# Softmax weights divided by their sums ahead of the transposes, in a local attention pipelined by a table of steps

## The chip, the core and the metric

The kernel runs on one core of a Trainium2 chip. Its engines have a queue of instructions each: PE (TensorE, matrix products and transposes, with PEld for the loading of its weights), DVE (VectorE), ACT (ScalarE), POOL (GpSimd) and SP (which issues most DMAs). They wait for one another by semaphores. The metric is the device time of one execution in microseconds (us); three executions of the kernel before took 692.07 us in the median (691.81 to 693.94).

## The reference

Two blocks are computed, each of them the input plus an attention branch plus a feed-forward branch. The first block is gated linear attention and a mixture of experts; the second is linear attention beside a branch of two layers of windowed attention. Only that last branch is touched. For one of its two layers, on 2 sequences of 1024 tokens (the kernel's four "b" of 512 tokens, taken in two pairs), with 8 heads of 64 and windows of 64 tokens that look at themselves and the window before:

```
q, k, v = split(shift_token(x) @ wqkv)         # 128 -> 3 x 512
q, k    = rotary(l2norm(q) * qs, l2norm(k) * ksc)
sim     = where(mask, -max, 8 q . k)           # 64 queries x 128 keys a window
attn    = softmax(sim)                         # exp(sim - max) / sum
x       = x + (attn @ v) @ wo
h       = layernorm(shift_token(x)) @ w1 + b1
x       = x + (h[:half] * gelu(h[half:])) @ w2 + b2
```

All numbers are f32.

## The kernel before, in words

The program has two parts. The first (about 0 to 250 us) holds the first block and isn't touched. The second is a software pipeline. Its unit is a tile of 128 tokens (two windows) of one layer, 32 tiles in all, numbered by tile_number. A tile's operations are cut into stages, and the table STEPS says for each engine which stages stand in a step and how many steps behind the first one each lies: ("exps", 2) in step s is the exps of tile s - 2. make_plan goes through the steps, and writes for each engine the stages of the table in the table's order. Beside them stand other stages at the marks "early", "mid" and "late" of single steps: the linear attention at its start, and after the last tile of each pair and layer the token shift, the layernorm, the two products of the feed-forward part and the transposes of the next state. These come LAST steps behind their pair's last tile. Most steps have nothing or little at the marks; here they are called light steps. In the last steps there is no new tile to begin with.

A tile goes through the pipeline so. PE projects q and k (project_qk), ACT copies them out of PSUM (raw, L920), squares them, and DVE and POOL rotate and normalise them (rotate1, rotate2, rotate, sums, inverse_norms, scale). PE transposes q and k (transpose_qk), ACT copies (qk_moved). PE computes the scores of both windows: 128 partitions (queries) by 8 heads by 128 keys. DVE subtracts each row's maximum (less_max, L1352 and L1356). ACT takes the exponential of 128x1024 in one instruction (exps, L950). PE transposes the eight 128x128 blocks of them (transpose_probs, L1504), ACT copies these (probs_moved, L957), and PE multiplies them with the values (weigh_values, L1749): here the transposed exponentials of one head and window are the stationary operand and the values with a column of ones the moving one (65 columns). So each head's output comes with the sum of its exponentials in its 65th column, in two PSUM banks. DVE takes the reciprocals of these sums out of PSUM and multiplies (normalise, L1363 and L1365). PE transposes the result (transpose_out, four times 128x128), ACT copies (out_moved, L962), PE projects (project_out, L1769), and DVE adds to x (updated, L1370).

PSUM has eight banks, which stages share: the banks of the transposed probabilities, 4 and 5, are also those of the transposed q and k. free(bank) makes PE wait for whoever reads the bank.

Of the kernel before, what the change touches and what calls it, by code (L numbers as in the profile page):

```python
# [9 lines left out]
ALU = mybir.AluOpType  # L10
ACT = mybir.ActivationFunctionType
# [40 lines left out]
def shape_constants(np):  # L52
# [47 lines left out]
STEPS = {  # L100
    "PE": (("project_qk", 0), ("transpose_probs", 3), ("early", 0), ("scores", 2), ("transpose_out", 4), ("project_v", 0),
           ("weigh_values", 3), ("transpose_qk", 1), ("project_out", 4)),
    "ACT": (("raw", 0), ("probs_moved", 3), ("early", 0), ("squares", 0), ("out_moved", 4), ("values", 0), ("exps", 2), ("qk_moved", 1)),
    "DVE": (("rotate", 1), ("rotate1", 0), ("early", 0), ("less_max", 2), ("mid", 0), ("sums", 0), ("normalise", 3), ("updated", 4)),
    "POOL": (("inverse_norms", 1), ("early", 0), ("scale", 1), ("rotate2", 0)),
    "SP": (("values_before", 0), ("early", 0)),
}
LAST = 4

# [205 lines left out]
def build(nc, A, out):  # L315
    with ExitStack() as ctx:
# [74 lines left out]
        rn = sb("rn", [P, 2, 16])  # L391
        mx = sb("mx", [P, 2, H1])
        rsi = sb("rsi", [P, 2, H1])
        NA = 36064
# [63 lines left out]
        vb = slots(V_AT + 2080, U, H1 * DV)  # L458
        on = slots(V_AT + 3120, U, 512)
        assert V_AT + 3120 + 1024 <= 2 * LANE  # L460

# [96 lines left out]
        PT_done = sem("PT_done"); PT_ready = sem("PT_ready"); av_done = sem("av_done")  # L558
        o_normed = sem("o_normed"); oT_done = sem("oT_done"); oT_ready = sem("oT_ready")
        wo_done = sem("wo_done"); y_updated = sem("y_updated")  # L560
# [85 lines left out]

        QK, SCORE, PB, OB = (0, 1), (2, 3), (4, 5), (6, 7)
        V_BANK, Q_BANK, K_BANK, OT_BANK, WO_BANK = 1, 4, 5, 0, 2

# [59 lines left out]
        with nc.Block() as block:  # L709
# [177 lines left out]
            def _(act):  # L887
# [60 lines left out]
                def exps(b, l, t):  # L948
                    act.wait_ge(below_max, tile_number(b, l, t) + 1)
                    a.activation(probs[:, b % 2], probs[:, b % 2], ACT.Exp).then_inc(exp_done, 1)  # L950

# [8 lines left out]
                def out_moved(b, l, t):  # L960
                    act.wait_ge(oT_done, tile_number(b, l, t) + 1)
                    a.activation(oT[:, b % 2], ps[:, OT_BANK, :], ACT.Copy).then_inc(oT_ready, 1)  # L962

# [118 lines left out]
            def _(dve):  # L1082
# [276 lines left out]
                def normalise(b, l, t):  # L1359
                    k, m = tile_number(b, l, t), b % 2  # L1360
                    dve.wait_ge(av_done, k + 1)
                    o = ps[:, OB[0]:OB[1] + 1, 0:HP * DV].rearrange("p i (j d) -> p i j d", d=DV)
                    step(v.reciprocal(rsi[:, m].rearrange("p (i j) -> p i j", i=2), o[:, :, :, D1]))  # L1363
                    settle()
                    v.tensor_tensor(on[:, m].rearrange("p (j i d) -> p i j d", i=2, d=D1), o[:, :, :, 0:D1],  # L1365
                                    bc(rsi[:, m].rearrange("p (i j) -> p i j", i=2), 3, D1), ALU.mult).then_inc(o_normed, 1)

# [132 lines left out]
            def _(pe):  # L1500
# [227 lines left out]
                def transpose_probs(b, l, t):  # L1728
                    k = tile_number(b, l, t)
                    pe.wait_ge(exp_done, k + 1)  # L1730
                    free(*PB)
                    for i in range(H1):
                        last = transpose(cols(ps[:, PB[i // HP], :], i % HP), cols(probs[:, b % 2], i))
                    last.then_inc(PT_done, 1)
                    for bank in PB:
                        read[bank] = (PT_ready, k + 1)

                def weigh_values(b, l, t):
# [3 lines left out]
                    pe.wait_ge(*values_landed(b, l, t))  # L1742
                    free(*OB)
                    for h in range(H1):
                        i, j = head_bank(h)
                        for w in range(2):
                            vals = (v_own(b, t) if w else vb[:, b % U])[:, h * DV:(h + 1) * DV]
                            at = (i * HP + j) * P + w * W
                            last = mm(ps[w * W:(w + 1) * W, OB[i], j * DV:(j + 1) * DV], probsT[:, b % 2, at:at + W], vals,  # L1749
                                      start=True, stop=True)  # L1750
                    last.then_inc(av_done, 1)
                    for bank in OB:
                        read[bank] = (o_normed, k + 1)

                def transpose_out(b, l, t):
                    k = tile_number(b, l, t)
                    pe.wait_ge(o_normed, k + 1)
                    free(OT_BANK)
                    for c in range(HP):
                        last = transpose(cols(ps[:, OT_BANK, :], c), cols(on[:, b % 2], c))  # L1760
                    last.then_inc(oT_done, 1)
                    read[OT_BANK] = (oT_ready, k + 1)

# [10 lines left out]
                for name, i, *rest in plan["PE"]:  # L1774
# [105 lines left out]
                    if name == "weigh_values":  # L1880
                        weigh_values(i, *rest)
                    if name == "transpose_out":
                        transpose_out(i, *rest)
                    if name == "project_out":
# [90 lines left out]
```

## Time and profile before

| | before |
| --- | --- |
| median of three runs | 692.07 us |
| profiled execution, its own time | 694.0 us |
| span of it in the trace | 692.2 us |
| PE, PEld busy | 596.4 (86%), 451.9 (65%) |
| DVE busy | 457.8 (66%) |
| ACT busy | 378.7 (55%) |
| POOL busy | 381.1 (55%) |

A busy share is an average over parts with different limits. In this trace the time is to be read by steps: the copy L920 stands once in each step, so the distance between two of its starts is the length of a step. An idle time with a releaser stands in brackets behind a row: the engine had nothing to do for so long, and the operation named there ended the wait.

### The profile page before, as it was taken

What the parts mean: (1) busy time and instruction counts of PE and PEld (TensorE: products, weight loads), DVE (VectorE), ACT (ScalarE), POOL (GpSimd) and SP (SyncE); (2) the same over time, 40 slices, a digit from 0 to 9 for tenths busy, and PEclk for the clock granted to TensorE, in tenths of its full rate; (3) what the DMA queues carried; (4) which work ended last, traced back from release to release, by engine and by line L of the source; (5) the groups of instructions that cost most, each with busy time, mean ns of one, the idle gap of its engine ahead of it and who ended that gap; (6) DMA issues with size and microseconds to landing.
All of it is one profiled execution on the core that took longest, in us unless ns stands there. A gap on an engine that the chain in (4) does not pass through costs nothing. (4 is left out here: it accounts for less than half of the span.)

```text
span 692.2 us, 13705 instructions
## 1 busy us (share of the span) xinstructions
PE 596.4 (86%) x5096; PEld 451.9 (65%) x5096; DVE 457.8 (66%) x928; ACT 378.7 (55%) x690; POOL 381.1 (55%) x250
## 2 busy tenths in 40 slices
PE   3548888996998788679999999999999999997867
PEld 3347777886897546456776657667666666575654
DVE  5845586163398513798898976789857889673253
ACT  4225755467655134267776665666737667545231
POOL 4483037001773664579999854887836897460010
PEclk9958999999999779899999999999999999999999
DMA  9945358566694100001111100001101001011001
GB/s 281 304 129 165 108 163 248 161 181 203 174 260 126 42 27 9 9 16 33 32 25 25 33 16 16 18 16 34 32 1 33 17 18 32 16 25 40 1 0 31
DMA packets 41148, 53.62 MB, mean 77 GB/s; under 512 B 5061, under 2 KB 29434, under 8 KB 41082
## 3 DMA queue, kind: packets, MB, share of 16 engines
q1 hardware_dynamic: 39034, 48.54, 25.1%
q0 software_dynamic: 2048, 4.20, 1.9%
q8 instruction: 42, 0.69, 0.4%
q14 instruction: 24, 0.20, 0.1%
HBM read 36.09 MB, written 9.18 MB: 65 GB/s over the span
## 5 line engine op out<-in xcount | busy, mean ns | idle before, releaser
L1504 PE MATMUL ps<-cst,arena 128*128 128x128 f32 x782 | 121.2, 287 | 53.1 <-DVE arena L1198 10.5
L1504 PEld LDWEIGHTS ps<-cst,arena 128*128 128x128 f32 x782 | 91.7, 146 | 83.9 <-issue 36.4
L825 POOL TENSOR_TENSOR rn<-ssq,cst 128x16 f32<-128x16 f32 x32 | 94.8, 2964 | 61.3 <-DVE ssq L1346 60.0
L832 POOL TENSOR_TENSOR arena<-arena,rn 128x1024 f32<-128x1024 f32 x32 | 72.2, 2258 | 33.7 <-DVE arena L1337 31.0
L819 POOL TENSOR_TENSOR arena<-arena,tabs 128x512 f32<-128x512 f32 x64 | 88.2, 1398 | 3.3 <-ACT arena L920 3.3
L785 POOL TENSOR_TENSOR arena<-arena 128x1152 f32<-128x1152 f32 x16 | 34.7, 2193 | 81.3 <-DVE arena L1198 49.8
L1681 PE MATMUL ps<-wqkv,arena 128*128 128x512 f32 x128 | 62.6, 612 | 4.9 <-ACT arena L908 2.6
L1328 DVE TENSOR_TENSOR arena<-arena,tabs 128x1024 f32<-128x1024 f32 x32 | 45.1, 1411 | 27.4 <-ACT arena L920 27.3
L920 ACT ACTIVATE arena<-ps 128x1024 f32<-128x1024 f32 x32 | 32.8, 1025 | 53.8 <-PE ps L1681 53.6
L990 ACT ACTIVATE arena<-ps,arena 128x128 f32<-128x128 f32 x184 | 52.3, 369 | 9.9 <-PE ps L1649 9.5
L1657 PE MATMUL ps<-arena 128*128 128x128 f32 x368 | 51.2, 284 | 2.6 <-ACT arena L996 2.4
L768 POOL TENSOR_TENSOR rstd<-ve,cst 128x4 f32<-128x4 f32 (+1 forms) x16 | 21.7, 1381 | 57.3 <-DVE ve L1106 57.2
L1649 PE MATMUL ps<-arena 128*128 128x128 f32 x368 | 50.6, 282 | 1.8 <-ACT arena L897 0.9
L1352 DVE TENSOR_REDUCE mx<-ps 128x8 f32<-128x1024 f32 x32 | 39.1, 1223 | 15.6 <-PE ps L1721 14.5
L1649 PEld LDWEIGHTS ps<-arena 128*128 128x128 f32 x368 | 46.4, 197 | 4.5 <-ACT arena L984 1.2
L950 ACT ACTIVATE arena<-arena 128x1024 f32<-128x1024 f32 x32 | 33.9, 1058 | 28.1 <-DVE arena L1356 28.0
L1657 PEld LDWEIGHTS ps<-arena 128*128 128x128 f32 x368 | 46.8, 199 | 3.6 <-ACT arena L990 3.1
L1749 PEld LDWEIGHTS ps<-arena 128*64 128x64 f32 x1024 | 32.5, 137 | 24.8 <-issue 23.9
L795 POOL DMA_INDIRECT slot_rows<-arena,slot x32 | 32.0, 1001 | 27.5 <-DVE slot L1302 18.3
L984 ACT ACTIVATE arena<-ps,arena 128x128 f32<-128x128 f32 x46 | 20.9, 455 | 42.9 <-PE ps L1504 27.9
L1222 DVE TENSOR_TENSOR arena<-ps,arena 128x576 f32<-128x576 f32 x32 | 24.2, 755 | 30.6 <-PE ps L1599 30.6
L1344 DVE TENSOR_REDUCE ssq<-arena 128x16 f32<-128x1024 f32 x32 | 38.7, 1210 | 5.5 <-ACT arena L927 5.5
(190 smaller groups left out, 1294.6 us busy)
## 6 DMA issues: line engine op xcount, KB each, us to landing
arena<-in_pack SPq DMA_DIRECT2D x46, 515.0 KB, 3.9
arena<-arena SPq DMA_DIRECT2D x56, 130.0 KB, 2.3
slot_rows<-arena SPq DMA_DIRECT2D x2, 1472.0 KB, 11.5
arena<-slot_rows SPq DMA_DIRECT2D x46, 64.0 KB
out_rows<-arena SPq DMA_DIRECT2D x46, 64.0 KB, 3.6
wqkv<-in_L_ffn_wqkv SPq DMA_DIRECT2D x1, 1536.0 KB
x<-in_x SPq DMA_DIRECT2D x4, 256.0 KB, 4.6
out<-x SPq DMA_DIRECT2D x4, 256.0 KB, 2.6
```

Source lines behind the costliest of these rows:

```text
L785: g.tensor_tensor(kv_of(u, t), bc(k, 1, D0 + 1), bc(v, 3, D0), ALU.mult).then_inc(kv_ready, 1)
L819: last = g.tensor_tensor(o[:, :, :, a:a + HD], q[:, :, :, c:c + HD], bc(tabs[:, l, 1, t, :, a:a + HD], 2, H1), ALU.mult)
L825: g.tensor_tensor(rn[:, b % 2], ssq[:, b % 2], mhalf, ALU.pow).then_inc(rn_ready, 1)
L832: g.tensor_tensor(qk, qk, bc(rn[:, b % 2], 2, D1), ALU.mult).then_inc(rotated, 1)
L990: last = a.activation(cols(hidT[:, i % 2], c), cols(ps[:, h_bank(i)], c), ACT.Gelu, bias=pack_parts(i)[3][:, c:c + 1])
L1328: step(v.tensor_tensor(front["t1"][:, s].rearrange("p (q h d) -> p q h d", q=2, h=H1), front["qn"][:, s].rearrange("p (q h d) -> p q h d", ...
L1344: step(v.reduce_sum(ssq[:, s], squared.rearrange("p (g d) -> p g d", d=D1), AX_X))
L1352: step(v.tensor_reduce(mx[:, m], s, AX_X, ALU.max))
L1504: return nc.tensor.transpose(dst, src, ident)
L1649: last = mm(cols(ps[:, h_bank(j)], c), cols(pack_parts(j)[0], c), xsT[:, j % 2], start=True, stop=True)
L1657: last = mm(ps[:, Y_BANK, 0:P], cols(hidT[:, j % 2], c), cols(pack_parts(j)[1], c), start=(c == 0), stop=(c == FC - 1))
L1681: last = mm(ps[:, QK[c], :], tiles(hT, b, t), wqkv[:, l, c * 512:(c + 1) * 512], start=True, stop=True)
```

## The change

The exponentials are taken head by head, in eight instructions of 128 columns, and each also writes the sum of what it computed (accum_out) into a new small tile, wsum. normalise no longer works on the output but on the exponentials: it waits for exps, takes the reciprocals of wsum (128x8) and multiplies the 128x1024 exponentials in place. transpose_probs waits for that. weigh_values swaps its operands: the values (64 columns, without the ones) are stationary and the transposed weights move, so that the output comes out transposed, all of it in one bank, the even and the odd heads in different halves of the partitions. transpose_out, its bank and the tile that normalise wrote are gone; out_moved copies that bank, and project_out and updated stand one step nearer to the tile's start. LAST is 3 instead of 4, so the stages behind a pair's last tile come one step earlier.

In the built program, PE's queue of one light step (names: ps is PSUM, arena and the w's are SBUF, out<-in) read before:

```order
L1681 MATMUL ps<-wqkv,arena 128x512 x2
L1504 MATMUL ps<-cst,arena 128x128 x8
L1704 MATMUL ps<-bandb,identb 128x512 x2
L1721 MATMUL ps<-arena 64x128 x16
L1504 MATMUL ps<-cst,arena 128x128 x4
L1687 MATMUL ps<-wqkv,arena 128x512
L1749 MATMUL ps<-arena 64x65 x16
L1504 MATMUL ps<-cst,arena 128x128 x8
L1769 MATMUL ps<-wo,arena 128x128 x4
```

and reads now:

```order
L1686 MATMUL ps<-wqkv,arena 128x512 x2
L1509 MATMUL ps<-cst,arena 128x128 x8
L1709 MATMUL ps<-bandb,identb 128x512 x2
L1726 MATMUL ps<-arena 64x128 x16
L1692 MATMUL ps<-wqkv,arena 128x512
L1755 MATMUL ps<-arena 64x64 x16
L1509 MATMUL ps<-cst,arena 128x128 x8
L1765 MATMUL ps<-wo,arena 128x128 x4
```

The four transposes of the output are gone; those of the probabilities keep their place ahead of the next tile's scores.

DVE's queue of a light step before, from the sum of the rotation on:

```order
L1337 TENSOR_TENSOR arena<-arena 128x1024
L1328 TENSOR_TENSOR arena<-arena,tabs 128x1024
L1352 TENSOR_REDUCE mx<-ps 128x8
L1356 TENSOR_TENSOR arena<-ps,mx 128x1024
L1344 TENSOR_REDUCE ssq<-arena 128x16
L1346 TENSOR_SCALAR ssq<-ssq 128x16
L1363 RECIPROCAL rsi<-ps 128x8
L1365 TENSOR_TENSOR arena<-ps,rsi 128x2x4x64
L1370 TENSOR_TENSOR xn<-xn,ps 128x128
```

and now:

```order
L1368 RECIPROCAL rsi<-wsum 128x8
L1371 TENSOR_TENSOR arena<-arena,rsi 128x1024
L1343 TENSOR_TENSOR arena<-arena 128x1024
L1334 TENSOR_TENSOR arena<-arena,tabs 128x1024
L1358 TENSOR_REDUCE mx<-ps 128x8
L1362 TENSOR_TENSOR arena<-ps,mx 128x1024
L1350 TENSOR_REDUCE ssq<-arena 128x16
L1352 TENSOR_SCALAR ssq<-ssq 128x16
L1375 TENSOR_TENSOR xn<-xn,ps 128x128
```

Reciprocal and product of normalise moved from behind the sums to the head of the step, and the product is over 1024 columns instead of 512.

ACT's queue of a light step now:

```order
L920 ACTIVATE arena<-ps 128x1024
L963 ACTIVATE arena<-ps 128x1024
L927 ACTIVATE arena<-arena 128x1024
L937 ACTIVATE arena<-ps 128x8x64
L968 ACTIVATE arena<-ps 128x512
L955 ACTIVATE arena,wsum<-arena 128x128 x8
L943 ACTIVATE arena<-ps 128x512
L946 ACTIVATE arena<-ps 128x4x128
```

Before, the output's copy (L962, 128x512) stood ahead of the values' (L937), and the exps were one instruction of 128x1024.

The core of the diff (names that only went and the new tile's line are left out):

```diff
-    "ACT": (("raw", 0), ("probs_moved", 3), ("early", 0), ("squares", 0), ("out_moved", 4), ("values", 0), ("exps", 2), ("qk_moved", 1)),
+    "ACT": (("raw", 0), ("probs_moved", 3), ("early", 0), ("squares", 0), ("values", 0), ("out_moved", 3), ("exps", 2), ("qk_moved", 1)),
...
-LAST = 4
+LAST = 3
...
-        QK, SCORE, PB, OB = (0, 1), (2, 3), (4, 5), (6, 7)
-        V_BANK, Q_BANK, K_BANK, OT_BANK, WO_BANK = 1, 4, 5, 0, 2
+        QK, SCORE, PB, OB = (0, 1), (2, 3), (4, 5), 6
+        V_BANK, Q_BANK, K_BANK, WO_BANK = 1, 4, 5, 2
...
                 def exps(b, l, t):
-                    act.wait_ge(below_max, tile_number(b, l, t) + 1)
-                    a.activation(probs[:, b % 2], probs[:, b % 2], ACT.Exp).then_inc(exp_done, 1)
+                    k, m = tile_number(b, l, t), b % 2
+                    act.wait_ge(below_max, k + 1)
+                    if k >= 2:
+                        act.wait_ge(probs_normed, k - 1)
+                    for i in range(H1):
+                        of_head = cols(probs[:, m], i)
+                        last = a.activation(of_head, of_head, ACT.Exp, accum_out=wsum[:, m, i:i + 1])
+                    last.then_inc(exp_done, 1)
...
                 def out_moved(b, l, t):
-                    act.wait_ge(oT_done, tile_number(b, l, t) + 1)
-                    a.activation(oT[:, b % 2], ps[:, OT_BANK, :], ACT.Copy).then_inc(oT_ready, 1)
+                    act.wait_ge(av_done, tile_number(b, l, t) + 1)
+                    a.activation(oT[:, b % 2], ps[:, OB, :], ACT.Copy).then_inc(oT_ready, 1)
...
                 def normalise(b, l, t):
                     k, m = tile_number(b, l, t), b % 2
-                    dve.wait_ge(av_done, k + 1)
-                    o = ps[:, OB[0]:OB[1] + 1, 0:HP * DV].rearrange("p i (j d) -> p i j d", d=DV)
-                    step(v.reciprocal(rsi[:, m].rearrange("p (i j) -> p i j", i=2), o[:, :, :, D1]))
+                    dve.wait_ge(exp_done, k + 1)
+                    step(v.reciprocal(rsi[:, m], wsum[:, m]))
                     settle()
-                    v.tensor_tensor(on[:, m].rearrange("p (j i d) -> p i j d", i=2, d=D1), o[:, :, :, 0:D1],
-                                    bc(rsi[:, m].rearrange("p (i j) -> p i j", i=2), 3, D1), ALU.mult).then_inc(o_normed, 1)
+                    weights = probs[:, m].rearrange("p (h j) -> p h j", j=P)
+                    v.tensor_tensor(weights, weights, bc(rsi[:, m], 2, P), ALU.mult).then_inc(probs_normed, 1)
...
                 def transpose_probs(b, l, t):
                     k = tile_number(b, l, t)
-                    pe.wait_ge(exp_done, k + 1)
+                    pe.wait_ge(probs_normed, k + 1)
...
-                            vals = (v_own(b, t) if w else vb[:, b % U])[:, h * DV:(h + 1) * DV]
+                            vals = (v_own(b, t) if w else vb[:, b % U])[:, h * DV:h * DV + D1]
                             at = (i * HP + j) * P + w * W
-                            last = mm(ps[w * W:(w + 1) * W, OB[i], j * DV:(j + 1) * DV], probsT[:, b % 2, at:at + W], vals,
+                            last = mm(ps[i * D1:(i + 1) * D1, OB, j * P + w * W:j * P + (w + 1) * W], vals, probsT[:, b % 2, at:at + W],
                                       start=True, stop=True)
```

## Rows read from the trace of the kernel before

**Rows 1.** Timeline of the copy L920: start us, us, engine, line [idle before <-releaser]
```profile
453.36 1.02 ACT L920 ACTIVATE arena<-ps 128x1024 f32<-128x1024 f32 x1 [0.97 <-PE ps L1681]
461.87 1.02 ACT L920 ACTIVATE arena<-ps 128x1024 f32<-128x1024 f32 x1 [1.51 <-PE ps L1681]
...
492.68 1.02 ACT L920 ACTIVATE arena<-ps 128x1024 f32<-128x1024 f32 x1 [0.94 <-PE ps L1681]
...
511.48 1.02 ACT L920 ACTIVATE arena<-ps 128x1024 f32<-128x1024 f32 x1 [1.89 <-PE ps L1681]
...
527.77 1.02 ACT L920 ACTIVATE arena<-ps 128x1024 f32<-128x1024 f32 x1 [0.92 <-PE ps L1681]
```

**Rows 2.** Windows, a drain step: length, PE PEld DVE ACT POOL busy (x), PEclk, DMA, GB/s
```profile
617.00:624.36 7.36, 6.35 (x95) 5.14 (x95) 5.31 (x8) 3.65 (x5) 6.01 (x6) 1.00 0.26 65
```

**Rows 3.** Timeline of all engines, the drain step from 624.36 on
```profile
624.36 1.06 PE L1504 MATMUL ps<-cst,arena 128*128 128x128 f32 x8 [0.93 <-ACT arena L946]
...
626.96 1.23 DVE L1352 TENSOR_REDUCE mx<-ps 128x8 f32<-128x1024 f32 x1 [3.20 <-PE ps L1721]
627.40 1.15 PE L1749 MATMUL ps<-arena 128*64 128x65 f32 x32
...
629.54 1.06 ACT L950 ACTIVATE arena<-arena 128x1024 f32<-128x1024 f32 x1 [1.44 <-DVE arena L1356]
```

**Rows 4.** Timeline of DVE, the second and third steps with normalising work
```profile
478.10 1.25 DVE L1111 TENSOR_SCALAR arena<-arena,mv,rstd 128x128 f32<-128x128 f32 x4
...
480.59 0.20 DVE L1363 RECIPROCAL rsi<-ps 128x8 f32<-128x8 f32 x1
...
481.44 0.28 DVE L1370 TENSOR_TENSOR xn<-xn,ps 128x128 f32<-128x128 f32 x1
...
483.02 1.23 DVE L1337 TENSOR_TENSOR arena<-arena 128x1024 f32<-128x1024 f32 x1
```

**Rows 5.** Timeline of all engines at the start of one light step
```profile
537.15 1.90 POOL L832 TENSOR_TENSOR arena<-arena,rn 128x1024 f32<-128x1024 f32 x1
537.34 2.80 DVE L1328 TENSOR_TENSOR arena<-arena,tabs 128x1024 f32<-128x1024 f32 x1 [1.14 <-ACT arena L920]
```

**Rows 6.** Timeline of PE behind the last attention steps
```profile
658.02 1.15 PE L1851 MATMUL ps<-arena 128*128 128x144 f32 x8
...
670.91 0.66 PE L1504 MATMUL ps<-cst,arena 128*128 128x128 f32 x4 [2.09 <-DVE arena L1111]
671.40 1.02 PE L1913 MATMUL ps<-arena,w 128*128 128x512 f32 x2
```

**Rows 7.** Timeline of ACT in the first part: four short instructions in a row
```profile
203.71 1.13 ACT L990 ACTIVATE arena<-ps,arena 128x128 f32<-128x128 f32 x4
```

**Rows 8.** Groups of ACT by form: busy us, mean ns | idle before
```profile
L977 ACT ACTIVATE wts<-wts 128x4 f32<-128x4 f32 x4 | 0.8, 206 | 6.2 <-DVE wts L1130 6.2
```

**Rows 9.** Timeline of PE, the shift products ahead of the scores
```profile
472.98 0.41 PE L1893 MATMUL ps<-xn,cst 128*128 128x64 f32 x2 [0.33 <-ACT arena L920]
...
473.93 0.59 PE L1704 MATMUL ps<-bandb,identb 128*128 128x512 bf16 x2
```

**Rows 10.** Timelines of ACT and PE, a step with the feed-forward part's second product
```profile
522.54 1.06 ACT L950 ACTIVATE arena<-arena 128x1024 f32<-128x1024 f32 x1
...
525.78 1.95 PE L1681 MATMUL ps<-wqkv,arena 128*128 128x512 f32 x4 [1.32 <-ACT arena L908]
```

**Rows 11.** Windows, a stretch of the start-up behind idle time of PE
```profile
302.50:306.00 3.50, 1.77 (x10) 1.73 (x9) 3.43 (x4) 1.41 (x2) 3.50 (x3) 0.68 0.34 76
```

**Rows 12.** Timeline of DVE and PE at the end of the hidden products
```profile
509.77 0.75 DVE L1485 SCALAR_TENSOR_TENSOR arena<-ps,colv,arena 85x512 f32<-85x512 f32 x1 [0.97 <-PE ps L1914]
...
511.28 1.04 PE L1504 MATMUL ps<-cst,arena 128*128 128x128 f32 x8
```

**Rows 13.** Timeline of POOL and DVE at the start of another step
```profile
491.62 2.90 POOL L825 TENSOR_TENSOR rn<-ssq,cst 128x16 f32<-128x16 f32 x1 [2.01 <-DVE ssq L1346]
...
492.49 1.22 DVE L1337 TENSOR_TENSOR arena<-arena 128x1024 f32<-128x1024 f32 x1
```

More of the change, by code:

```diff
@@ L100 @@
 STEPS = {
-    "PE": (("project_qk", 0), ("transpose_probs", 3), ("early", 0), ("scores", 2), ("transpose_out", 4), ("project_v", 0),
-           ("weigh_values", 3), ("transpose_qk", 1), ("project_out", 4)),
-    "ACT": (("raw", 0), ("probs_moved", 3), ("early", 0), ("squares", 0), ("out_moved", 4), ("values", 0), ("exps", 2), ("qk_moved", 1)),
-    "DVE": (("rotate", 1), ("rotate1", 0), ("early", 0), ("less_max", 2), ("mid", 0), ("sums", 0), ("normalise", 3), ("updated", 4)),
+    "PE": (("project_qk", 0), ("transpose_probs", 3), ("early", 0), ("scores", 2), ("project_v", 0), ("weigh_values", 3),
+           ("transpose_qk", 1), ("project_out", 3)),
+    "ACT": (("raw", 0), ("probs_moved", 3), ("early", 0), ("squares", 0), ("values", 0), ("out_moved", 3), ("exps", 2), ("qk_moved", 1)),
+    "DVE": (("normalise", 3), ("rotate", 1), ("rotate1", 0), ("early", 0), ("less_max", 2), ("mid", 0), ("sums", 0), ("updated", 3)),
     "POOL": (("inverse_norms", 1), ("early", 0), ("scale", 1), ("rotate2", 0)),
@@ L392, in build @@
         mx = sb("mx", [P, 2, H1])
+        wsum = sb("wsum", [P, 2, H1])
         rsi = sb("rsi", [P, 2, H1])
@@ L458, in build @@
         vb = slots(V_AT + 2080, U, H1 * DV)
-        on = slots(V_AT + 3120, U, 512)
-        assert V_AT + 3120 + 1024 <= 2 * LANE
+        assert V_AT + 3120 <= 2 * LANE
         hT, x1T = xhat, xnT
@@ L558, in build @@
         PT_done = sem("PT_done"); PT_ready = sem("PT_ready"); av_done = sem("av_done")
-        o_normed = sem("o_normed"); oT_done = sem("oT_done"); oT_ready = sem("oT_ready")
+        probs_normed = sem("probs_normed"); oT_ready = sem("oT_ready")
         wo_done = sem("wo_done"); y_updated = sem("y_updated")
@@ L1742, in weigh_values @@
                     pe.wait_ge(*values_landed(b, l, t))
-                    free(*OB)
+                    free(OB)
                     for h in range(H1):
@@ L1746, in weigh_values @@
                         for w in range(2):
-                            vals = (v_own(b, t) if w else vb[:, b % U])[:, h * DV:(h + 1) * DV]
+                            vals = (v_own(b, t) if w else vb[:, b % U])[:, h * DV:h * DV + D1]
                             at = (i * HP + j) * P + w * W
-                            last = mm(ps[w * W:(w + 1) * W, OB[i], j * DV:(j + 1) * DV], probsT[:, b % 2, at:at + W], vals,
+                            last = mm(ps[i * D1:(i + 1) * D1, OB, j * P + w * W:j * P + (w + 1) * W], vals, probsT[:, b % 2, at:at + W],
                                       start=True, stop=True)
                     last.then_inc(av_done, 1)
[L1752 to L1762, printed above, removed]
+                    read[OB] = (oT_ready, k + 1)
                 def project_out(b, l, t):
@@ L1881, in _ @@
                         weigh_values(i, *rest)
-                    if name == "transpose_out":
-                        transpose_out(i, *rest)
                     if name == "project_out":
```

## The prediction

> **What bounds the kernel now.** I read the page's busy shares first, then the second part of the span step by step. The reader is to see four things.
>
> First, the changed stages run in about 35 steps between 252 and 655 us, and the steps are of a few kinds, which the starts of the copy L920 (one per step) measure [rows 1]: a light step takes 461.87 - 453.36 = 8.51 us (there are ten such, and two more that carry another stage on PE), three steps with normalising work take 492.68 - 461.87 = 30.81 (three such sets), a step with the hidden products 18.80 (three), a step with the second product of the feed-forward part 16.29 (three). ScalarE waits for PE's projection ahead of each of these copies: in light steps PE is the bound.
>
> Second, when no new tiles come in, PE has gaps: the drain step of 617.00 to 624.36 took 7.36 us with 6.35 of PE busy, at full clock [rows 2]. What closes such a step is a ring through the softmax: transposes of the probabilities (PE), scores of the next tile (PE), less_max (DVE), exps (ScalarE), and again transposes. In that step transposes start at 624.36, less_max at 626.96, exps at 629.54 [rows 3]: 5.18 us from transposes to exps. The exps take 1.06, and the rest of 7.36 is the copies behind them, which free the transposes' banks. Light steps of 8.51 have 1.15 us of slack over this ring.
>
> Third, DVE has work of its own behind less_max in the steps with normalising [rows 4]; fourth, GpSimd can hold DVE up: L1328 took 2.80 while L832 ran, where others of its size take 1.2 [rows 5].
>
> **The change part by part.** On PE: four transposes less per tile, 671.40 - 670.91 = 0.49 us [rows 6]. A light step's PE work falls to 8.02. On ScalarE: one exps of 1.06 becomes eight of 128 columns, each with a sum. The built program has 256 ScalarE instructions that the code doesn't spell, one behind each of these ACTIVATEs (8 x 32), which writes the sum out. On DVE: reciprocal and product move from the end of a step (behind weigh_values, where nobody waited long) to the front of the next, between exps and transposes, and the product grows from 128x512 out of PSUM to 128x1024 with both inputs in SBUF.
>
> So normalise enters the ring. The new ring: 5.18, exps E, a hand-over of 0.05, the reciprocal 0.20 [rows 4], the product 1.23 as L1337 of the same size took [rows 4], another hand-over 0.05 (less_max is two passes of 1.23, so 626.96 + 2.46 = 629.42 against the exps' 629.54 leaves 0.12 for two of them [rows 3]). The copies behind exps now run beside normalise. T = 6.71 + E.
>
> The waits that this adds: the first transpose of probabilities waits for the product, and behind it in PE's queue stand scores, values and output; normalise waits for the exps at the head of DVE's queue, and behind it stand rotate (for which GpSimd's L832 waits), rotate1 and less_max. Rotate and rotate1 take 2 x 1.23 and PE's transposes and scores 2.60, so they end together, and DVE adds nothing to the ring unless it is held up. The one bank of weigh_values is read a step before it is written again, and the exps' new wait is for a product of two tiles back: both cost nothing while a step lasts 8 us.
>
> E is not in the trace. ACTIVATEs of 128x128 in a row took 1.13 for four [rows 7], 0.28 each; the shortest ACTIVATE (four columns) took 0.206 [rows 8], the nearest row to a write-out of one column. From below: the write-outs cost nothing, 8 x 0.28 = 2.26. From above: nothing overlaps, 8 x (0.31 + 0.206) = 4.1, with 0.31 for one ACTIVATE alone (0.206 for four columns and (1.06 - 0.206)/1020 for each of 124 more). I take 0.28 + 0.12 for each, 0.12 being a write-out of which somewhat less than half is hidden, as the ACTIVATEs' own pitch hides a part: E = 3.2, so T = 9.91.
>
> The sum, against the profiled execution (694.0, span 692.2; the median 692.07 is 1.9 lower):
> - Ten light steps, 9.91 for 8.51: +14.0. The two with another stage on PE at half: +1.4.
> - Sets of three. DVE's work W behind less_max now delays normalise: in the second step from 478.10 to 483.02 less the old normalise (480.59 to 481.44), 4.92 - 0.85 = 4.07 [rows 4]; in the first without L1111's 1.25, 2.82. Ring with W: 6.61 + max(E + 0.10, W), and 473.93 - 472.98 = 0.95 of shift products ahead of the scores in the first two [rows 9]. That is 10.86 + 11.63 + 9.91 = 32.40 for 30.81, +1.6, three times: +4.8.
> - Steps with the second product. PE's next projection waits there for a copy that stands behind exps on ScalarE (idle 1.32 at 525.78, behind exps of 522.54 [rows 10]): E's growth of 3.2 - 1.06 = 2.14 goes straight to the end, three times: +6.4. PE idles 3.5 us instead of 1.3, and where it idled long the granted clock was 0.68 over 3.50 us [rows 11], a loss of 1.1: in two of them a projection follows, +2.2.
> - Steps with hidden products. DVE's last product ends 510.52, the transposes start 511.28 [rows 12]; a normalise of 1.53 between them costs 0.77, the four transposes give 0.49: +0.3, three times +0.8.
> - Start-up: three exps before the steps are steady; between 0 and 6.4, I take +2.
> - Drain step: 9.91 for 7.36, +2.5.
> - The end. With one step less, the last pair's shift and normalising come a step earlier and no longer stand behind the linear part's last stages, 658.02 to 671.40 [rows 6]. Between 0 and 13.4 gained; half, as PE has work of its own there: -7.
> Together +27.1: 721.1 as profiled, 719 against the median.
>
> weigh_values: the weights of the array are now the values, 64 columns of probabilities move instead of 65, and two calls follow each other in the same column group. It took 1.15 for 32 passes [rows 3]. If passes in different groups still run side by side, nothing changes; if none do, 32 x 0.066 = 2.1, half of a 128-column pass (1.06/8 [rows 3]). The output copy, now ahead of exps on ScalarE, ends about when less_max does, so growth there would land on the ring. I take nothing, as every second pass still changes its group.
>
> GpSimd and DVE. L1328 was held up by L832 [rows 5]; both of its inputs lie in SBUF. But L1337, of the same kind, took 1.22 while L825 ran [rows 13]. After the change the product falls beside the next tile's L825, so I give it no lock. The Trainium skill says in "SBUF — State Buffer", section "Who interferes with whom", that a VectorE instruction with two SBUF inputs and a GpSimd instruction that reads SBUF exclude each other for the whole instruction. L832 agrees, L825 does not here (1.22 at 492.49). By the rule alone the product would lose up to 1.6 us in each step, the third rival's price.
>
> **The rivals.**
> 1. PE stays the bound. This needs E under 1.3, so that T is below 8.02. Then about 20 steps are 0.49 shorter, -10, and the end gives -7: 675. Against it: four such ACTIVATEs alone took 1.13 [rows 7]. This one is on the other side; it decides at E = 1.3.
> 2. ScalarE's short instructions overlap more than L990's. By the rows, 128 columns cost 0.107 above the fixed part; if half of 0.206 is hidden, 0.21 each and E = 1.7: T = 8.41. Then light steps -1, sets +1.8, second products +1.9 and clock +1, hidden +0.8, start +0.7, drain +1, end -7: 691, no change. For it: L990 reads a second operand, exps doesn't. Against it: the 256 write-outs. The Trainium skill's "ScalarE: Activation LUTs", section "What ACT_TABLE_LOAD costs", states 186 ns and 0.833 ns per column for an ACTIVATE with immediates, and 93 ns of overlap between neighbours; by that an estimate is 8 x 0.2 + 0.1 = 1.7 without write-outs. The row of 0.206 for four columns agrees with its fixed part.
> 3. Locks. The new order on DVE puts L1328 where L832 begins. Each such case costs 2.80 - 1.22 = 1.58; on the 18 light and normalising steps +28: 747. For it: the raw copy that L1328 waits for now follows longer exps. Against it: L1328 stands right behind the product that releases L832.
> 4. Unpaired passes in weigh_values: up to +0.95 on some 16 steps, +15: 734.
> 5. The clock. PE now waits about 1.9 us in each light step; 1.1 lost per step [rows 11], on 14 steps +15: 734. Against it: the drain step idled twice by about 1 us at clock 1.00 [rows 2].
>
> **How the numbers follow.** Forecast 52% (E from 2.26 to 4.1 moves about 20 steps by up to -0.94 and +0.9: 700 to 737; with the unknown end, up to 7 more on either side, its own range is 699 to 742, since both ends together are unlikely), rival 1 4%, rival 2 8%, rival 3 11%, rival 4 10%, rival 5 8%, and 7% for what I don't see, on both sides. The range 699 to 747 holds the forecast, rivals 4 and 5 and most of 3: 8 in 10. A measurement tells about 0.3% (2 us) from no change. Faster: rival 1 and half of the rest, 0.07. Same: rival 2, 0.08. Slower: 0.85.
>
> **What would show it.** Right: a light step of 9 to 11 us between raw copies; eight ACTIVATEs in 2.3 to 4 us; PE idle 1 to 3 us ahead of the probabilities' transposes, released by DVE's product; the product at 1.2; weigh_values at 1.15; steps with the second product 2 us longer. Wrong: light steps near 8.0 with PE gapless (rival 1), near 8.4 (rival 2), products or L1328 at 2.5 and more (rival 3), weigh_values at 1.7 and more (rival 4), transposes at 2 us (rival 5). The forecast falls if exps take under 1.8 us, since the ring then is no longer than the 8.51 of before.

## The result and the profile after

The changed kernel took 726.39 us in the median of four runs (721.28 to 726.98), the kernel before 691.94 beside it: recorded ratio 1.0443, 95% interval 1.0405 to 1.048. It is slower, by about 34 us between these two medians; their quotient is 1.050, while the recorded ratio, beside which the experiments' ratios are set, makes it 31 us. The prediction was 719 (699 to 747), slower. The profiled execution took 726.98, its span is 725.1, 32.9 more than before.

The page of the kernel after, its first two parts (busy us, share of the span, instructions):

```profile
span 725.1 us, 13927 instructions
...
PE 596.9 (82%) x4968; PEld 441.4 (61%) x4968; DVE 466.6 (64%) x928; ACT 420.1 (58%) x1170; POOL 385.1 (53%) x250
```

ScalarE works 41 us more than before. Its groups by form show why (the one exps of the kernel before took 1.06 for each of 32 tiles, 34 us):

```profile
L955 ACT ACTIVATE arena<-arena 128x128 f32<-128x128 f32 x256 | 75.0, 297 | 5.1 <-DVE arena L1362 5.0
L955 ACT ACTIVATION_READ_ACCUMULATOR arena<-arena 128x1 f32 x256 | 48.5, 189 | 0.0
```

The 256 instructions that the code doesn't spell are there, 0.189 us each. Now one light step, in the timeline of all engines (start us, us, engine, line; idle before and releaser in brackets). These lines answer to [rows 3]:

```profile
344.34 1.01 ACT L920 ACTIVATE arena<-ps 128x1024 f32<-128x1024 f32 x1
...
345.04 1.09 PE L1509 MATMUL ps<-cst,arena 128*128 128x128 f32 x8 [0.88 <-DVE arena L1371]
...
348.58 1.20 PE L1755 MATMUL ps<-arena 128*64 128x64 f32 x32
...
348.99 1.23 DVE L1362 TENSOR_TENSOR arena<-ps,mx 128x1024 f32<-128x1024 f32 x1
...
349.82 0.60 ACT L968 ACTIVATE arena<-ps 128x512 f32<-128x512 f32 x1 [0.53 <-PE ps L1755]
...
350.31 0.30 ACT L955 ACTIVATE arena<-arena 128x128 f32<-128x128 f32 x1
...
350.51 0.19 ACT L955 ACTIVATION_READ_ACCUMULATOR arena<-arena 128x1 f32 x1
350.60 0.30 ACT L955 ACTIVATE arena<-arena 128x128 f32<-128x128 f32 x1
...
351.63 2.90 POOL L825 TENSOR_TENSOR rn<-ssq,cst 128x16 f32<-128x16 f32 x1
...
352.55 0.19 ACT L955 ACTIVATION_READ_ACCUMULATOR arena<-arena 128x1 f32 x1
...
352.77 0.20 DVE L1368 RECIPROCAL rsi<-wsum 128x8 f32<-128x8 f32 x1 [0.75 <-ACT arena L955]
353.01 1.22 DVE L1371 TENSOR_TENSOR arena<-arena,rsi 128x1024 f32<-128x1024 f32 x1
...
353.60 1.01 ACT L920 ACTIVATE arena<-ps 128x1024 f32<-128x1024 f32 x1
...
354.29 1.09 PE L1509 MATMUL ps<-cst,arena 128*128 128x128 f32 x8 [0.87 <-DVE arena L1371]
```

The ring is seen whole. Transposes to exps 350.31 - 345.04 = 5.27; the exps, from 350.31 to the end of the last write-out at 352.74, 2.43; from there over reciprocal and product to the next transposes 1.55. Together 9.25, and the raw copies are 9.26 apart. PE waits 0.87 for DVE's product in each such step. Before, it was busy for all of two light steps (windows view: length, then PE, PEld, DVE, ACT, POOL busy, clock, DMA):

```profile
327.05:344.06 17.01, 17.01 (x202) 12.13 (x201) 14.80 (x19) 12.22 (x16) 16.50 (x9) 1.00 0.15 34
```

The output's copy ends at 350.42 and less_max at 350.22: the tie on ScalarE that the prediction named.

Where the 32.9 us went, from the starts of L920 and, behind the last one, of the transposes (sums over the steps of a kind):

| piece | before | after | more | predicted |
| --- | --- | --- | --- | --- |
| up to the first tile (not touched) | 251.9 | 253.7 | +1.9 | 0 |
| start-up, five steps | 66.7 | 72.4 | +5.7 | +2 |
| 12 light steps | 103.8 | 111.3 | +7.6 | +15.4 |
| three sets with normalising | 92.5 | 99.4 | +6.9 | +4.8 |
| three steps with hidden products | 56.4 | 57.4 | +1.0 | +0.8 |
| three steps with the second product | 46.0 | 56.1 | +10.1 | +8.6 |
| drain step, and the rest to the linear part | 13.6 | 18.6 | +5.0 | +2.5 |
| from the linear part on | 61.6 | 55.7 | -5.9 | -7 |

The pieces come to 32.3; 0.6 more lies in the change from L920 to the transposes as the mark. One of the 12 light steps after is the first one without a new tile. The untouched part isn't told apart from scatter: in the traces of the experiments the first tile's copy started anywhere from 249.9 to 256.4.

### The profile page after: what moved, and what is told of

Its sections match the earlier page's. It is cut to its first block, busy times and chain, and to the rows that moved or that the text cites. A ratio compares the mean times of both kernels' runs of the same rounds, so it can differ in the third digit from the quotient of the medians.

```text
span 725.1 us, 13927 instructions
## 1 busy us (share of the span) xinstructions
PE 596.9 (82%) x4968; PEld 441.4 (61%) x4968; DVE 466.6 (64%) x928; ACT 420.1 (58%) x1170; POOL 385.1 (53%) x250
## 4 chain that ended last, share of the span: by engine, by line
PE 54%; DVE 21%; ACT 13%; issue 7%; DMA 2%; POOL 2%; SPq 0%; DVEq 0%; ACTq 0%; POOLq 0%
PE ps L1509 8%; ACT arena L955 7%; PE ps L1726 5%; DVE arena L1371 5%; PE ps L1662 4%; PE ps L1654 4%; PE ps L1755 4%; PE ps L1692 3%; PE ps L1920 3%; PE ps L1907 3%; PE ps L1908 3%; PE ps L1604 3%; PE ps L1709 2%; POOL slot_rows L795 2%; DVE mx L1358 2%
## 5 line engine op out<-in xcount | busy, mean ns | idle before, releaser
L1509 PE MATMUL ps<-cst,arena 128*128 128x128 f32 x654 | 104.0, 294 | 80.1 <-DVE arena L1371 36.5
L1509 PEld LDWEIGHTS ps<-cst,arena 128*128 128x128 f32 x654 | 77.7, 149 | 114.0 <-DVE arena L1371 59.2
L825 POOL TENSOR_TENSOR rn<-ssq,cst 128x16 f32<-128x16 f32 x32 | 93.8, 2931 | 61.7 <-DVE ssq L1352 60.2
L832 POOL TENSOR_TENSOR arena<-arena,rn 128x1024 f32<-128x1024 f32 x32 | 80.7, 2521 | 54.0 <-DVE arena L1343 53.2
L819 POOL TENSOR_TENSOR arena<-arena,tabs 128x512 f32<-128x512 f32 x64 | 84.2, 1334 | 4.9 <-ACT arena L920 4.9
L955 ACT ACTIVATE arena<-arena 128x128 f32<-128x128 f32 x256 | 75.0, 297 | 5.1 <-DVE arena L1362 5.0
L996 ACT ACTIVATE arena<-ps,arena 128x128 f32<-128x128 f32 x184 | 52.5, 370 | 11.5 <-PE ps L1654 11.0
L963 ACT ACTIVATE arena<-ps 128x1024 f32<-128x1024 f32 x32 | 32.8, 1024 | 31.9 <-PE ps L1509 31.8
L1334 DVE TENSOR_TENSOR arena<-arena,tabs 128x1024 f32<-128x1024 f32 x32 | 39.9, 1247 | 15.1 <-ACT arena L920 15.1
L920 ACT ACTIVATE arena<-ps 128x1024 f32<-128x1024 f32 x32 | 32.6, 1018 | 29.0 <-PE ps L1686 29.0
L955 ACT ACTIVATION_READ_ACCUMULATOR arena<-arena 128x1 f32 x256 | 48.5, 189 | 0.0
L937 ACT ACTIVATE arena<-ps 128x512 f32<-128x512 f32 x32 | 19.1, 598 | 46.1 <-PE ps L1692 46.1
```

What stands on the lines that cost most here:

```text
L819: last = g.tensor_tensor(o[:, :, :, a:a + HD], q[:, :, :, c:c + HD], bc(tabs[:, l, 1, t, :, a:a + HD], 2, H1), ALU.mult)
L825: g.tensor_tensor(rn[:, b % 2], ssq[:, b % 2], mhalf, ALU.pow).then_inc(rn_ready, 1)
L832: g.tensor_tensor(qk, qk, bc(rn[:, b % 2], 2, D1), ALU.mult).then_inc(rotated, 1)
L955: last = a.activation(of_head, of_head, ACT.Exp, accum_out=wsum[:, m, i:i + 1])
L996: last = a.activation(cols(hidT[:, i % 2], c), cols(ps[:, h_bank(i)], c), ACT.Gelu, bias=pack_parts(i)[3][:, c:c + 1])
L1509: return nc.tensor.transpose(dst, src, ident)
```

## The experiments

All ratios are to the kernel before on the same chip. There it took 695 to 697 us in the median, so times are compared by the ratio and by the steps of the traces. Lengths of steps are distances between starts of L920 (L921 in three kernels).

**One exps instruction again.** In the changed kernel:

```diff
-                    for i in range(H1):
-                        of_head = cols(probs[:, m], i)
-                        last = a.activation(of_head, of_head, ACT.Exp, accum_out=wsum[:, m, i:i + 1])
-                    last.then_inc(exp_done, 1)
+                    a.activation(probs[:, m], probs[:, m], ACT.Exp).then_inc(exp_done, 1)
```

> The changed kernel with the exponentials in one instruction of 1024 columns again and no sums: normalise divides by ones, so the output is not normalised; all waits and places stay. Theory (the ring through the softmax, of which the eight short exps are the larger part): the ring falls from 9.25 to 9.25 - 2.43 + 1.06 = 7.9 us, PE becomes the bound, light steps take about 8.0, in all about 698 us. Rival (the product with two SBUF inputs and the wait at the head of DVE's queue are what costs): light steps stay at 8.9 or more, 718 us or more.

Measured: 705.78 us, ratio 1.0127 (1.0053 to 1.0202). Light steps fell from 9.26 to 8.41, so the eight exps are the larger part, but not to 8.0. The trace shows another wait that binds:

```profile
342.79 1.06 PE L1765 MATMUL ps<-wo,arena 128*128 128x128 f32 x8
...
343.88 0.29 DVE L1375 TENSOR_TENSOR xn<-xn,ps 128x128 f32<-128x128 f32 x1
...
344.09 0.20 DVE L1368 RECIPROCAL rsi<-wsum 128x8 f32<-128x8 f32 x1
...
344.32 1.22 DVE L1371 TENSOR_TENSOR arena<-arena,rsi 128x1024 f32<-128x1024 f32 x1
...
345.60 1.09 PE L1509 MATMUL ps<-cst,arena 128*128 128x128 f32 x8
```

normalise stands at the head of DVE's step, right behind updated (L1375) of the step before, and updated waits for PE's output projection (L1765, which ends at 343.85), the last of the same tile's chain over weigh_values and the output's copy. That is a second ring, 8.41 from transposes to transposes (337.19 to 345.60), which the first one had covered.

**Eight exps without sums.** The same loop, with `accum_out` left out.

> The changed kernel with eight exps but without the sums' write-outs: normalise divides by ones, so the output is not normalised. Theory A (the write-outs are hidden, the pitch of 0.292 is that of a short ACTIVATE): eight exps still take 2.3 to 2.4 us, light steps 9.2, 724 us. Theory B (each write-out holds the next ACTIVATE up by about 0.09): pitch 0.2, eight in 1.7 us, light steps 8.5, about 710 us.

Measured: 710.03 us, ratio 1.0197 (1.0152 to 1.0243), theory B:

```profile
356.31 1.69 ACT L955 ACTIVATE arena<-arena 128x128 f32<-128x128 f32 x8
```

Eight follow each other at 0.20 us, 1.69 in all, and light steps are 8.52, which is the ring's other 6.82 and 1.69. With the sums the pitch was 350.60 - 350.31 = 0.29: a write-out of 0.189 delays the next ACTIVATE by 0.09. The row of L990 [rows 7] from which the prediction took 0.28 was of ACTIVATEs out of PSUM with a second operand. What made them dearer is most likely the operand: L990 takes 0.369 in the mean, L996, out of PSUM without one, 0.294. Here the Trainium skill, "ScalarE: Activation LUTs", section "What ACT_TABLE_LOAD costs", is borne out: the estimate by it, 186 ns + 128 x 0.833 less 93 of overlap, is 0.20.

**No division.** normalise left out, the transposes wait for exp_done.

> The changed kernel without normalise: eight exps with sums stay, the transposes wait for the exps, the weights are not divided. Theory (ring): the 1.55 us of normalise go, but the transposes then wait for the copies of the next tile's q and k, which stand behind the exps on ScalarE and free the same banks (1.2): the ring is 5.27 + 2.43 + 1.2 = 8.9, light steps 8.9, about 719 us. Rival (normalise's place is the whole cost): light steps 8.0, about 698 us.

Measured: 706.75 us, ratio 1.0157 (1.0111 to 1.0203). Light steps are 8.79, near the ring's 8.9, and the wait is the one expected, for the copy that frees the banks:

```profile
356.67 0.30 ACT L953 ACTIVATE arena<-arena 128x128 f32<-128x128 f32 x1
...
357.44 0.58 ACT L946 ACTIVATE arena<-ps 128x512 f32<-128x512 f32 x1
...
358.17 1.06 PE L1503 MATMUL ps<-cst,arena 128*128 128x128 f32 x8 [0.43 <-ACT arena L946]
```

The total is 12 us less than I expected, since the steps with normalising went back to 30.4 (from 32.8) and one start-up step from 16.4 to 13.1. So the division costs less in the light steps than outside them.

**The exps alone, in the kernel before.** Its one ACTIVATE replaced by the loop of eight with sums that nobody reads.

> The kernel before with nothing changed but its exps: eight instructions of 128 columns with sums that nobody reads. Theory (ring): 5.18 + 2.43 + 1.12 = 8.7 us instead of 7.36, only 0.2 above PE's 8.51, so light steps of 8.7; the steps with the second product grow by 1.4 each, the drain steps by 1.4: about 702 us, so that the exps alone cost less than a third of the change. Rival (the exps are the change's whole cost wherever they stand): 720 us or more.

Measured: 715.78 us, ratio 1.0291 (1.0244 to 1.0338): much nearer to the rival, about 20 us and not 10. From exps to exps the light steps were 8.74, as expected, and 9.90 in others. The trace of two neighbours:

```profile
337.50 1.90 POOL L833 TENSOR_TENSOR arena<-arena,rn 128x1024 f32<-128x1024 f32 x1
...
337.68 2.80 DVE L1333 TENSOR_TENSOR arena<-arena,tabs 128x1024 f32<-128x1024 f32 x1 [1.14 <-ACT arena L921]
...
340.40 1.21 DVE L1357 TENSOR_REDUCE mx<-ps 128x8 f32<-128x1024 f32 x1
...
342.98 0.31 ACT L954 ACTIVATE arena<-arena 128x128 f32<-128x128 f32 x1 [1.73 <-DVE arena L1361]
...
347.33 1.23 DVE L1333 TENSOR_TENSOR arena<-arena,tabs 128x1024 f32<-128x1024 f32 x1 [0.88 <-ACT arena L921]
...
351.71 0.31 ACT L954 ACTIVATE arena<-arena 128x128 f32<-128x128 f32 x1 [0.57 <-DVE arena L1361]
```

Behind longer exps the raw copy (L921) comes late, DVE waits for it, GpSimd's L833 begins in the meantime, and DVE's rotate1 (L1333) is held up to 2.80; less_max stands behind it. Four light steps and two with normalising show that; in the kernel before it is two light steps [rows 5]. In the changed kernel it occurs once (2.11, at the first light step), since normalise keeps DVE busy until the raw copy is done (L1334 takes 1.25 in the mean). So what I had as rival 3 is a cost of late exps, where nothing stands between. It is not the whole miss: of the 18.1 us by which this trace is longer than that of the kernel before, light steps and sets with normalising make 6.5, the steps with the second product 5.7, the drain 4.6 (its step took 10.37 for 7.36, with the granted clock at 0.83 from 629.00 to 639.00) and the start-up 2.1.

**normalise ahead of updated, with one exps.** In DVE's table:

```diff
-    "DVE": (("normalise", 3), ("rotate", 1), ("rotate1", 0), ("early", 0), ("less_max", 2), ("mid", 0), ("sums", 0), ("updated", 3)),
+    "DVE": (("rotate", 1), ("rotate1", 0), ("early", 0), ("less_max", 2), ("mid", 0), ("sums", 0), ("normalise", 2), ("updated", 3)),
```

> The one-exp kernel (no sums, output not normalised), with normalise moved in DVE's table from the head of the next step to the place behind sums and ahead of updated. In the one-exp run the light steps were 8.41, not the 8.0 that I expected, and its trace shows normalise right behind updated, which waits for PE's output projection. Theory (a second ring: transposes, weigh_values, the output's copy, projection, updated, normalise): with normalise ahead of updated the ring opens, light steps 8.0, the steps with normalising shrink as their statistics now stand behind normalise; about 695 us. Rival (DVE is simply full): light steps stay at 8.4.

Measured: 698.78 us, ratio 1.0042 (1.0022 to 1.0061). Light steps of 8.16 and 8.25; the windows view shows PE full:

```profile
331.00:347.00 16.00, 16.00 (x192) 11.12 (x191) 15.33 (x19) 12.03 (x16) 15.49 (x9) 1.00 0.16 36
```

So the second ring was real, and opened by this move. With one exps and normalise in this place the division adds 0.018 to the ratio of the swap alone (below), not the 0.027 of its place at the head. PE's floor after the swap is 8.16, not the 8.02 that I took: the values' projection now follows the scores directly and takes 1.06 to the next product, where behind the four transposes it took 0.95, and weigh_values takes 1.13 instead of 1.09.

**The same move in the whole changed kernel.**

> The changed kernel, whole, with the same one move of normalise ahead of updated. Theory: light steps stay at 9.26, as the ring through the eight exps is longer than the second ring; of the three steps with normalising, the second and third shrink from 11.3 to 10.2 or so, since DVE's statistics no longer delay normalise, about 3 x 2.5 us, and the step with hidden products by 0.5: about 717 us. Rival (DVE's order doesn't matter there, the copies and locks do): 724 or more.

Measured: 721.48 us, ratio 1.0402 (1.0339 to 1.0466), not to be told from the changed kernel's 1.0443. Light steps stayed at 9.26, as expected, but the second and third step with normalising are 11.79 and 11.40, no shorter than 11.34 and 11.30. A window over these two steps:

```profile
379.03:402.21 23.18, 19.32 (x206) 13.06 (x206) 22.70 (x46) 16.81 (x50) 17.66 (x11) 1.00 0.11 25
```

DVE is busy 22.70 of 23.18. Its sum of work seems to count there and not its order, which no run separates further; the statistics moved from one side of normalise to the other. In that sum L1117 took 2.10 and 2.43, beside GpSimd's L819, instead of the 1.25 that its like took in [rows 4].

**The ring in halves.** In the kernel of the last run, less_max's subtraction, exps, normalise and the transposes signal and wait by halves of four heads. Of exps and normalise:

```diff
+                        if i % HP == 0:
+                            act.wait_ge(below_max, 2 * k + 1 + i // HP)
...
+                        if i % HP == HP - 1:
+                            last.then_inc(exp_done, 1)
...
+                    for n in range(2):
+                        part = slice(n * HP, n * HP + HP)
+                        dve.wait_ge(exp_done, 2 * k + 1 + n)
+                        step(v.reciprocal(rsi[:, m, part], wsum[:, m, part]))
+                        settle()
+                        v.tensor_tensor(weights[:, part], weights[:, part], bc(rsi[:, m, part], 2, P), ALU.mult).then_inc(probs_normed, 1)
```

> As the last, and the ring cut in halves of four heads: less_max's subtraction, the exps, normalise and the transposes signal by halves. Theory: the ring through the exps falls to about 7.6; exps then wait for the output's copy ahead of them on ScalarE, which makes 8.3; light steps 8.3 to 8.5, about 704 us. Rival (the ring isn't what sets the step, ScalarE's or DVE's sum of work is): light steps 9.0 or more, 714 us.

Measured: 711.27 us, ratio 1.0214 (1.0168 to 1.026). Light steps of 8.36 as expected, shorter than the 8.51 of before; the total is 7 us more than expected, as the sets with normalising stay at 32.7 and the steps with the second product at 20. The light steps are now full on nearly every engine:

```profile
343.00:368.00 25.00, 24.43 (x286) 16.52 (x285) 24.39 (x35) 21.01 (x69) 24.23 (x14) 1.00 0.12 28
```

**Halves, and the values' projection ahead of the transposes.** V_BANK 7 instead of 1, ("project_v", 0) behind ("project_qk", 0), ("values", 0) behind ("raw", 0).

> As the last, with the values' projection ahead of the transposes (in a bank of its own) and its copy behind raw, so that the output's copy comes 1.06 earlier. Theory: the exps no longer wait for that copy; PE (8.0) or DVE (some 8.3 with the halves' extra instructions) sets the light step: 8.1 to 8.4, about 701 us, so still not faster than before, because eight exps are dearer in the steps with a table load, at the start and in the drain. Rival: the copies of raw and values now delay the copy of the probabilities, light steps 8.8 or more.

Measured: 711.96 us, ratio 1.0253 (1.0209 to 1.0297). The exps do wait for less_max alone now, but light steps alternate between 8.28 and 8.6: no gain over the last kernel.

**The swap alone.** One exps and no normalise, all else as changed.

> The changed kernel with one exps of 1024 columns and without normalise: what is left of the change is the swapped weigh_values, the four transposes less and the earlier end; the weights are not divided. With the runs so far this closes a square of four (one or eight exps, division in the ring or none). Theory: the ring is 5.27 + 1.06 + 1.2 = 7.5, so PE's 8.02 sets light steps of 8.0 to 8.1; DVE loses 0.85 a step as well, and the end comes 6 us earlier: about 676 us. Rival (the swap itself costs, by the output's copy ahead of the exps): light steps 8.5, 688 us or more.

Measured: 685.18 us, ratio 0.9861 (0.9826 to 0.9897). Light steps of 8.16 with PE full:

```profile
328.00:344.80 16.80, 16.80 (x196) 11.64 (x195) 13.61 (x15) 11.99 (x16) 16.29 (x9) 1.00 0.15 35
```

So the swap (without any division, so not a kernel to use) gives 10 us and not 16: 0.35 a light step and not 0.49, and the steps with the second product stay 0.7 to 1.4 above 16.29. With this the square of four (division in the ring or not, one or eight exps) is closed. Ratios: swap alone 0.986; with the division 1.013; with the eight exps 1.016; with both 1.044. Either adds about 0.03 (20 us), and together they add up.

**The table load put where ScalarE is idle, in the kernel before.** At the start of each of the three steps with the second product:

```diff
+                    if name == "ffn_out" and i % U == 0 and (rest[0] + 1 < L or i + U < B):
+                        a.activation(warm[:], cst[:, 0:1], ACT.Exp)
```

> The kernel before with one exponential of a single column put on ScalarE at the start of each step with the second product (ahead of squares), so that the table load of 1.28 us falls where ScalarE is idle for 5 us and not ahead of the exps. Nothing else is changed. Theory: in these three steps the exps, and the state's copies that PE's next projection waits for, come 1.28 earlier; PE's wait there was 1.32, so that steps of 16.3 become 15.0: 3 to 4 us less, ratio 0.995. Rival (the load is hidden behind PE's transposes anyway): no change within 0.2%.

Measured: 693.91 us, ratio 0.9986 (0.9967 to 1.0006): no gain that can be told. The steps went from 16.29 to 15.91:

```profile
516.01 1.28 ACT L1070 ACT_TABLE_LOAD   x1
...
524.37 1.06 ACT L951 ACTIVATE arena<-arena 128x1024 f32<-128x1024 f32 x1 [0.57 <-DVE arena L1359]
...
526.64 0.59 ACT L908 ACTIVATE arena<-ps 64x512 f32<-64x512 f32 x1 [0.23 <-PE ps L1507]
...
527.98 1.96 PE L1684 MATMUL ps<-wqkv,arena 128*128 128x512 f32 x4 [0.94 <-ACT arena L909]
```

The load is off the path, but the state's copies now wait for PE's transposes of the state: of 1.28 only 0.38 was not covered by them.

**The same in the halves kernel.**

> The halves kernel with the same early table load. Theory: its steps with the second product were 19.9 and 20.2, of which 1.28 is the load; they become 18.6 and 18.9, three times: about 707.5 us. It stays slower than before, as DVE fills the light steps (8.36) and the steps with normalising (32.7 for 30.8).

Measured: 707.12 us, ratio 1.015 (1.0105 to 1.0196). The three steps fell from 19.9, 20.2 and 15.1 to 17.6, 17.0 and 13.7, more than the 1.28 expected: in the first of them PE's wait fell from 3.79 to 2.36, and the granted clock up to the next copy rose from 0.84 (430.00 to 440.40) to 0.92 (432.00 to 441.00), in the second from 0.75 to 1.00. No kernel here with the whole change beats the one before.

## Why the prediction came near, step by step

- **normalise enters the ring, and the ring replaces PE as the bound:** held. T = 6.71 + E was predicted, 6.82 + E measured (9.25 with E of 2.43); PE waits for DVE's product as foretold, though 0.87 us and not 1 to 3.
- **E was the mis-sized term:** 3.2 taken, 2.43 measured, near the lower bound of 2.26. I priced an ACTIVATE at the pitch of L990 (0.28) and added 0.12 for the write-out; the eight without sums show 0.20, and the write-out 0.09. So the light steps grew by 0.75 and not by 1.40, and their term of +15.4 became +7.6 (which holds 1.6 for half clock in the one step without a new tile).
- **Two light steps of the kernel before were misread.** The prediction laid their 9.35 to another stage on PE. PE's queue is the same in them; they are the two in which GpSimd's L832 holds L1328 up, so that less_max comes late and PE waits for it:

```profile
445.07 2.80 DVE L1328 TENSOR_TENSOR arena<-arena,tabs 128x1024 f32<-128x1024 f32 x1 [1.14 <-ACT arena L920]
...
450.48 1.13 PE L1769 MATMUL ps<-wo,arena 128*128 128x128 f32 x8 [0.61 <-DVE arena L1356]
```

  The changed kernel has no such step (all are 9.26 at most, but for the one at half clock), which gave back twice the 0.84 that they took more.
- **The other terms were too small and made up for it.** Steps with the second product: +10.1 for +8.6 even with the smaller E. In the first of them the table load starts 1.45 later in its step than before, as the output's copy, which waits for weigh_values, now stands ahead of it: a term that I left out of the sum. That and E's 1.37 make its +2.85. The load and what waits behind it:

```profile
434.77 0.60 ACT L968 ACTIVATE arena<-ps 128x512 f32<-128x512 f32 x1 [0.53 <-PE ps L1755]
...
435.39 1.28 ACT L955 ACT_TABLE_LOAD   x1
...
436.68 0.31 ACT L955 ACTIVATE arena<-arena 128x128 f32<-128x128 f32 x1
...
441.32 1.95 PE L1686 MATMUL ps<-wqkv,arena 128*128 128x512 f32 x4 [3.79 <-ACT arena L908]
```

  PE's wait went from 1.32 [rows 10] to 3.79. The clock, predicted to fall in two of the three, fell in one: in the second, behind the same 3.79, the projection took 3.75 for 1.95 (granted clock 0.75 from 533.00 to 543.74), and the step grew by 4.65.
- **Sets with normalising:** +6.9 for +4.8. Between starts of transposes, which the sum went by, the first set's steps took 10.68, 11.63 and 10.25, where 10.86, 11.63 and 9.91 were computed. In the third I let E govern, but there too L1117 stands behind less_max, 2.21 long beside GpSimd's L819 (its like took 2.46 in that step of the kernel before), and normalise comes after it, 1.03 after the exps' end at 402.83:

```profile
399.06 2.51 POOL L819 TENSOR_TENSOR arena<-arena,tabs 128x512 f32<-128x512 f32 x2
...
400.21 2.21 DVE L1117 TENSOR_SCALAR arena<-arena,mv,rstd 128x128 f32<-128x128 f32 x4
...
403.86 0.20 DVE L1368 RECIPROCAL rsi<-wsum 128x8 f32<-128x8 f32 x1
```

  Another 1.06 is the second set's third step, 12.36 for 11.30: its scores took 1.99 for 1.10, with the granted clock at 0.67 from 493.17 to 498.30.

- **Start-up:** +5.7 for +2. One step shows it: normalise stands behind DVE's work for the second pair, PE sits idle 5.26 us, and the transposes then run at half clock (the granted clock is 0.50, the lower level of 1.2 GHz, from 302.00 to 306.00), 1.97 for 1.06 [rows 3]:

```profile
300.60 0.20 DVE L1368 RECIPROCAL rsi<-wsum 128x8 f32<-128x8 f32 x1
...
302.11 1.97 PE L1509 MATMUL ps<-cst,arena 128*128 128x128 f32 x8 [5.26 <-DVE arena L1371]
```

  Without the division that step was 13.1 instead of 16.4.
- **Drain:** +3.5 for the step of [rows 2], +2.5 predicted; windows of the two steps without a new tile show the granted clock at 0.84 and 0.83, where before it was 1.00 [rows 2]. That is the difference between 10.84 and the ring's 9.25:

```profile
639.99:650.82 10.83, 8.23 (x92) 6.00 (x92) 7.73 (x10) 6.78 (x23) 8.12 (x4) 0.84 0.28 75
650.82:661.66 10.84, 7.46 (x91) 5.93 (x91) 5.25 (x6) 5.03 (x20) 4.73 (x6) 0.83 0.12 27
```

- **The end:** -5.9 for -7. The guess of half was a guess; it held.
- **weigh_values keeps its pace:** 1.20 for 1.15 (rival 4's 2.1 didn't come). **The product isn't locked out:** 1.22 at 353.01 while L825 ran from 351.63, as before [rows 13], so for that pair the rule of the Trainium skill, "SBUF — State Buffer", section "Who interferes with whom", is not borne out: the product does not wait for L825. **Rival 5** (half clock in the light steps) neither: a window over three of them has the clock at 1.00; it struck in the drain, at the start and in two single steps, as said above.

```profile
344.34:372.12 27.78, 25.14 (x288) 16.92 (x288) 23.78 (x28) 22.10 (x71) 25.39 (x14) 1.00 0.11 25
```

- **What lay hidden below:** even with E at 1.06 rival 1 would not have come. A second ring over updated held the step at 8.41, and PE's floor was 8.16, not 8.02.

So the sign and the mechanism were right and the sum was right within its range, by errors that cancelled: -7.8 in the light steps, about +13 elsewhere (1.9 of it in the part that isn't touched). That it came so near is luck.

## What to carry to other kernels

An operation that is moved into a recurrence (here softmax to scores to softmax, one step around) is paid in every step, however idle its engine is, for all that exceeds the slack the ring had (here the ring grew from 7.36 to 9.25, its slack was 1.15, and the light step grew by 0.75); sum the ring before and after, and look for the next ring right below it. Splitting one long instruction into eight with a side output multiplies the fixed cost; price it by the plain pitch of short instructions of the same operands plus what the side output adds, not by one row of another kind. And steps that are not the common one (start, table loads, drains) made up more of the loss than the light steps did: 20.8 us against 7.6.

## What the runs showed of the hardware

A sum taken by ScalarE beside an ACTIVATE showed as an instruction of its own (0.189 us, 128x1), which delayed the next ACTIVATE by 0.09: pitch 0.29 with it, 0.20 without. GpSimd's L832 took 2.8 us in the light steps (1.90 in [rows 5]) where DVE's L1334 of two SBUF inputs had begun just before it; where L832 began first, [rows 5], it was DVE's product that took longer. The one that came first kept its time:

```profile
355.29 1.22 DVE L1334 TENSOR_TENSOR arena<-arena,tabs 128x1024 f32<-128x1024 f32 x1
...
355.45 2.81 POOL L832 TENSOR_TENSOR arena<-arena,rn 128x1024 f32<-128x1024 f32 x1 [0.92 <-DVE arena L1343]
```

The granted clock fell behind some waits of PE and not behind others as long. Behind 1.91 us (up to 395.12) the granted clock was 1.00 and the scores took 1.10; behind 1.92 us (up to 493.17) it was 0.67 over the next 5.13 us, and they took 1.99. Behind 3.79 us the projection took 1.95 at clock 1.00 in one step (441.32), and 3.75 at 0.50, the lower level, in the next of its kind (539.95).
